# GpSimd makes the mask of tile 3 at another place of its opening order

## The diff under test

The call that makes the mask of tile 3 moves down GpSimd's list: it stood behind the mask of tile 2 and ahead of tile 1's residual sum; it now stands behind tile 1's layer norm and the low part of its transposed rows, and ahead of the first of the repeated steps, which begins with the last 6 blocks of the mask of tile 4 and tile 0's `pairs`. No instruction is added, removed or altered.

```diff
             mean_of(0)
             rstd_of(0)
             whole_mask(2, 0)
-            whole_mask(3, 1)
             residual(1, 1)
             mean_of(1)
             rstd_of(1)
             low_of_x2t(1)
+            whole_mask(3, 1)
             all_tiles(0, T + 1, step)
```

## The program it belongs to

```python
# x: 3327 x 256 f32, adj: 3327 x 3327 int32
x = x + gnn(layernorm(x), adj)
x = x + experts(layernorm(x))

def gnn(x, adj):
    mask = adj > 0
    agg = mask @ x / max(mask.sum(1), 1)
    return relu(concat(x @ W_self + b_self, agg @ W_nb + b_nb) @ W_comb + b_comb)

def experts(x):                       # 8 heads, 128 keys, top 16
    q = x @ W_q                       # two halves per head
    sx, sy = top16(q[0] . keys[0]), top16(q[1] . keys[1])
    scores, idx = top16(all sums sx + sy)
    h = softmax(scores) * gelu(x . down_embed[idx])
    return sum(h * up_embed[idx])
```

## Baseline

| | before |
|---|---|
| time, median of 3 runs | 467.29 us (466.82 to 467.65) |
| the profiled execution, its time and its span | 466.25 us, 464.5 us |
| VectorE (DVE) busy | 438.2 us, 94% |
| TensorE (PE) busy | 416.1 us, 90% |
| ScalarE (ACT) busy | 356.1 us, 77% |
| GpSimd (POOL) busy | 293.6 us, 63% |
| granted TensorE clock, mean | 0.969 of full speed |

### One profiled run, no edit

The page is one execution under the profiler, slowest core; times in us unless marked ns, Lnnn a source line. Parts: engine busy times, 40 slices in busy tenths (PEclk is TensorE's granted clock), DMA queues, the critical chain, the costliest instruction groups (busy, mean ns, idle before and its releaser), DMA issues.

```text
span 464.5 us, 10812 instructions
## 1 busy us (share of the span) xinstructions
PE 416.1 (90%) x2659; PEld 285.1 (61%) x2659; DVE 438.2 (94%) x3113; ACT 356.1 (77%) x637; POOL 293.6 (63%) x625
## 2 busy tenths in 40 slices
PE   2799899999999999999999999999999999997412
PEld 2588556766676567666776667667766776673101
DVE  5876979999999999999999999999999999999983
ACT  3856548888888888898889888988898889846432
POOL 4656335657765776567756776677666866677552
PEclk9999999999999999999999999999999999998955
DMA  8996702245225532553245324542454241000001
GB/s 285 392 422 227 289 4 72 99 171 181 95 89 183 182 106 78 183 182 114 85 168 181 132 72 163 183 147 67 152 183 159 73 157 36 12 13 0 13 13 34
DMA packets 21069, 62.67 MB, mean 135 GB/s; under 512 B 2395, under 2 KB 16526, under 8 KB 17806
## 3 DMA queue, kind: packets, MB, share of 16 engines
q1 hardware_dynamic: 21006, 61.98, 38.4%
HBM read 55.42 MB, written 3.41 MB: 127 GB/s over the span
## 4 chain that ended last, share of the span: by engine, by line
DVE 38%; PE 22%; POOL 20%; issue 9%; ACT 7%; SPq 2%; DMA 2%; POOLq 0%; ACTq 0%; DVEq 0%
DVE rest L840 9%; DVE s L835 6%; DVE s L845 6%; POOL cand L388 5%; PE ob_bank L1117 5%; PE sim_ps L1142 5%; DVE rem L862 4%; DVE rem L872 4%; DVE top L867 3%; DVE top L857 2%; PE agg_ps L1091 2%; POOL mask L478 2%; PE agg_ps L1090 2%; POOL prob L416 2%; ACT inv L580 2%
## 5 line engine op out<-in xcount | busy, mean ns | idle before, releaser
L1091 PE MATMUL agg_ps<-hi,mask 128*128 128x257 f16 x650 | 146.7, 273 | 0.0
L1090 PE MATMUL agg_ps<-lo,mask 128*128 128x256 f16 x625 | 139.8, 273 | 0.0
L840 DVE MATCH_REPLACE8 rest<-s,sim_sb 128x128 f32<-128x128 f32 x416 | 110.0, 275 | 0.0
L835 DVE MAX8 s<-sim_sb 128x8 f32<-128x128 f32 x416 | 89.3, 276 | 1.0 <-ACT sim_sb L624 1.0
L845 DVE MAX8 s<-rest 128x8 f32<-128x128 f32 x416 | 89.6, 277 | 0.0
L624 ACT ACTIVATE sim_sb<-sim_ps,wsim_scale 128x512 f32<-128x512 f32 x104 | 70.8, 681 | 18.7 <-PE sim_ps L1142 18.6
L1142 PE MATMUL sim_ps<-wsim_hi,x2t_hi 128*128 128x512 f16 x208 | 79.8, 384 | 2.4 <-DVE wsim_lo L806 1.9
L1142 PE MATMUL sim_ps<-wsim_lo,x2t_hi 128*128 128x512 f16 x208 | 79.4, 382 | 0.0
L1091 PEld LDWEIGHTS agg_ps<-hi,mask 128*128 128x128 f16 x650 | 65.1, 100 | 7.7
L1090 PEld LDWEIGHTS agg_ps<-lo,mask 128*128 128x128 f16 x625 | 61.2, 98 | 7.1 <-issue 0.2
L1142 PE MATMUL sim_ps<-wsim_hi,x2t_lo 128*128 128x512 f16 x208 | 62.3, 381 | 0.0
(11 more groups left out here) (144 smaller groups left out, 806.2 us busy)
## 6 DMA issues: line engine op xcount, KB each, us to landing
raw<-in_adj_t SPq DMA_DIRECT2D x25, 1664.0 KB, 7.4
x_cur<-in_x SPq DMA_DIRECT2D x25, 128.0 KB, 7.0
out_x<-out_sb SPq DMA_DIRECT2D x25, 128.0 KB, 6.3
xs_cur<-xs SPq DMA_DIRECT2D x24, 128.0 KB, 7.3
xs<-in_x SPq DMA_DIRECT2D x3, 768.0 KB, 7.2
x<-in_wq_t SPq DMA_DIRECT2D x4, 512.0 KB, 10.9
raw<-in_adj_t SPq DMA_DIRECT2D x2, 832.0 KB, 8.3
x<-in_keys_t SPq DMA_DIRECT2D x4, 256.0 KB, 11.6
```

The lines of the kernel that those rows point to most:

```text
L835: done = [signal(dve.max(best[k][:, 0:8], sim_sb[:, b, q]), sb_) for k, q in enumerate(rows)]
L840: done[k] = signal(dve.match_replace(rest[:, k], best[k][:, 0:8], sim_sb[:, b, q], TAKEN), sb_)
L1090: pe.matmul(agg_ps[b][:, 0:D], mask[:, b, c], lo[:, c], start=False, stop=False)
L1091: mm = pe.matmul(agg_ps[b][:, 0:D + 1], mask[:, b, c], hi[:, c, 0:D + 1], start=(c == 0), stop=(c == T - 1))
```

## Timing with the edit

Change in run time: -0.41%.

The kernel took 465.06 us in the median of 6 runs (464.67 to 466.19), against 467.0 us before, timed beside it (466.78 to 467.65). The ratio is 0.9959, with a 95% interval of 0.9946 to 0.9972: 1.9 us faster, between 1.3 and 2.5.

The account below looks back on a forecast made before the run. The prediction took TensorE to be bound by VectorE where the change acts, idle 1.89 us until the second key quarter's low part is done. Removing that whole wait gave 467.29 - 1.89 = 465.4 us, range 464.6 to 466.6 us.

Parts of the forecast that it names:

- TensorE's idle time of 1.89 us ahead of the second quarter goes whole: TensorE, second key quarter: split should end near 46.34, before TensorE is free at 46.53, so 1.89 us come off the chain.
- The split ends after 1.23 us instead of 3.25: VectorE's low part of the second key quarter: should take 1.23 us, like the third and fourth quarters, ending about 46.34.
- The excess has its cause beside it: VectorE's second-quarter split: its 2.02 us excess comes from GpSimd's first mask instruction of tile 3, running from 44.96 to 47.25.
- The mask costs nothing at its new place: GpSimd ahead of the first pairs: the 3.16 us mask leaves pairs ending near 65.9, with about 1.7 us of slack.
- The adjacency load that is released 14 us later still lands in time: Next adjacency load, after mask 3: released 14 us later, it still has time to land, so the whole gain carries through.
- The strongest way to the other side, 468.1 us: First repeated step: if GpSimd paces it, pairs ends at 65.9 instead of 65.1 and the time becomes 468.1 us.

## Review

### Why the prediction was right

The prediction was 465.4 us, and 465.06 us were measured. The gain forecast was 1.89 us, off a base of 467.29; the gain measured was 1.94 us, off the 467.0 timed beside it. The cause was the one forecast; its size was read from TensorE's idle time, though the length of VectorE's split set it, and it came so close because the two differ here by only 0.08 us.

The main cause of the outcome is a wait between two engines that the profile shows as work. Before, VectorE's split of the second key quarter started 0.15 us behind GpSimd's 2.33 us instruction for the mask of tile 3, ended 1.07 us behind the end of that, and showed 3.25 us, where the same split takes 1.28 us with the mask elsewhere. TensorE waited for it, idle for 1.89 us. With the mask left in its early place, and only held until the split was done, the kernel took 464.64 us; with the 20-block part of the mask alone put back beside the split it took 466.72 us, against 466.87 us for the kernel before.

Point by point:

- *TensorE's idle time of 1.89 us ahead of the second quarter goes whole, and it sets the gain, since the split is done 0.19 us before TensorE is free.* The idle time went from the profile, but it was not what set the gain. The lengths shown for TensorE's rows run past the start of the next row (46.36 + 0.38 = 46.74, against 46.58), so starts are the better measure: from the start of the pair of transposes ahead to the start of the quarter it was 46.15 to 48.42, 2.27 us, before, and 46.58 to 46.88, 0.30, after. That is 1.97 us less, exactly what the split lost. A pair of transposes of the same shape with no wait behind it takes 0.22 us to the next start (46.36 to 46.58), so TensorE still waits some 0.08 us. Its quarter starts 0.06 us behind the split's end after the change (46.82 and 46.88) just as before it (48.36 and 48.42). So the split still sets this start, and the gain is the split's excess and not TensorE's idle time.
- *The split ends after 1.23 us instead of 3.25.* It took 1.28. The estimate came from the two later splits of the same shape, 2.46 us for both; the excess was thus 1.97 us and not the 2.02 of the prediction.
- *The excess has its cause beside it, in GpSimd's first instruction of the mask of tile 3.* This is shown: VectorE's split ended 1.07, 1.08 and 1.07 us behind the end of GpSimd's instruction in three kernels (the one before, and two with only 20 or only 6 of the mask's 26 blocks beside the split), whether that instruction took 2.33 or 0.83 us, and the split took 1.28 us where no mask ran beside it. The prediction had read this time as about 1.2 us, though its own rows give 1.07 (47.29 and 48.36). The mask's second instruction took 1.80 us before the change, when it ended 0.69 us behind the split, and 0.83 at its new place. What makes the one engine wait for the other is not shown by any of the runs.
- *The mask costs nothing at its new place.* It cost nothing. It took 2.32 + 0.83 us there beside VectorE's ranking, the pairs ended at 66.11 us, and VectorE came to them at 67.97: 1.86 us of slack, where about 1.7 had been reckoned. TensorE first read the mask at 68.76, 5.2 us after it was made.
- *The adjacency load that is released 14 us later still lands in time.* It started at 63.62 us, the loads of that stretch took 7.0 us at most, and GpSimd read it at 75.72 without waiting. With the mask only held until the split was done, this load started early, at 50.09, and the kernel took 464.64 us, so the place of the load is not where the gain comes from.
- *The strongest way to the other side, 468.1 us, was that GpSimd's pairs pace the first step.* They do not: VectorE's first reading of them came 1.96 us sooner, counted from the opening's first residual, and the whole kernel took 1.94 us less.

Where only the 20 blocks were moved, the 6 blocks left behind cost part of the gain: with 0.83 us of mask beside the split the kernel took 465.53 us, the split 1.75 us, and the profile shows 0.39 us of idle time of TensorE.

### What to carry to other kernels

An instruction that takes far longer than its twins of the same shape (here 3.25 us for 1.28), with another engine's instruction ending a little less than one normal length before its own end (here 1.07 us, of 1.28), may hold a wait that the profile books as work; look beside it, on the other engine's timeline. When that instruction is on the path, try moving or holding the other engine's work: here that was worth nearly the whole excess, 1.94 of 1.97 us, since the work had 1.86 us of slack left at its new place. Holding it back with one wait did as much as moving it (464.64 us and 465.06). And read what a shorter wait is worth from the starts on both sides of it, since the idle time shown here, 1.89 us, was less than the 1.97 us by which the starts came closer.

### What was not expected of the hardware

GpSimd seems to wait for VectorE too, and the change left this in place. GpSimd's residual of tile 1 took 1.86 us after the change (1.64 before), where one of the same shape in the first step took 0.73. The row of the kernel before:

```profile
52.62 1.64 POOL L441 TENSOR_TENSOR x<-r,x_cur 128x256 f32<-128x256 f32 x1 [3.56 <-ACT r L600]
```

After the change it ended at 52.94, and the two splits that VectorE ran beside it ended at 49.88 + 2.47 = 52.35, the same 0.59 us ahead as before (54.26 and 53.67), although the residual had started 1.20 us behind the splits' start and not 1.41. No run moved it, so that is as far as the cause is shown. VectorE's splits were not stretched by it, 2.47 us for the two. This cost nothing: ScalarE came to the sum only behind other work, at 55.98 us.

Not every VectorE instruction was stretched. The one-column reciprocal and the MAX8 took 0.14 to 0.16 us and, for four, 0.86 to 0.87 us beside GpSimd's masks; with none beside them, after the change, they took 0.16 (at 45.46) and 0.87 (at 47.28). A copy out of `tp_ps`, a buffer that TensorE writes, took 0.41 us inside the mask's second instruction before the change and 0.42 with no mask beside it after.
